# Three attention layers over eight cores: the value bias moves into the copy of the turned attention output, and the keys of tiles 16 and 17 are projected ahead

## The chip, the cores and the metric

The kernel runs on all eight cores of one Trainium2 chip. Each core works on its own 16 of the 128 sequences, with no traffic between cores. The metric is the device time of the slowest core in microseconds, the median of several executions.

## What is computed

`x` and `ctx` are 128 sequences of 64 rows with 128 features. Cut to what matters, the reference is three attention layers of 16 heads (8 features each) and a feed-forward layer:

```python
# layer 0: queries from x, keys and values from ctx, relu on all three, queries masked
q, k, v = relu(x @ Wq + bq), relu(ctx @ Wk + bk), relu(ctx @ Wv + bv)
h = norm(softmax(mask(q k^T / sqrt(8))) v + x) * gamma + beta
# layer 1
q, k, v = t @ wq + bq, t @ wk + bk, t @ wv + bv
t = norm(t + (softmax(q k^T / sqrt(8)) v) @ wo + bo) * g + b
# layer 2: queries from t, keys and values from the other stream, same form with its own weights
# feed-forward
out = norm(t + relu(t @ w1 + b1) @ w2 + b2) * g3 + b3
```

In the kernel layer 1 takes keys and values from the running state and layer 2 takes them from the context `ctx`. The value bias `bv` of layers 1 and 2 is constant over the keys, and the softmax weights of a row sum to one, so it may be added to the attention output instead of to the values: `(P v + bv) @ wo = (P v) @ wo + bv @ wo`.

## The kernel before

**Tiles.** A tile is two sequences (128 rows). A core has 8 tiles, and each goes through 3 attention layers, so there are 24 steps `Tile(0)` to `Tile(23)`; tiles 8 to 15 are layer 1, tiles 16 to 23 are layer 2. Below, "step i" is one pass of the loop `for i in range(1, FFN_AT)`, which every engine's program has; it is software-pipelined over several tiles.

**One step on TensorE (PE), in program order.** Turn the state of tile i+3 (from layer 1 on; L441). Project keys (L469), queries (L486) and values (L501) of tile i+2 into `proj_bank`. Turn the weighed values of tile i-2 back (L567). If i is in `AHEAD`, project the keys of a layer-2 tile ahead of time into `ot_bank` (L451). From layer 1 on, the output projection of tile i-3 (L587). Turn the first half of the shifted scores of tile i (L532). Scores of tile i+1 (L520). Weigh the values of tile i-1 (L553). Turn the attention output of tile i-2 (L578). Turn the second half of the scores of tile i (L532). Each engine waits only on semaphores and runs its own list in the order written.

**VectorE (DVE).** Per step: the row maxima of the scores (L945), the two halves of the subtraction (L953), then the reciprocal of the sums (L965), the residual (L990), the normalised output (L976) and the norm's moments (L1000, L1004). There is one set of score banks: the scores of tile i+1 are written only after both subtractions of tile i.

**ScalarE (ACT).** Per step: the exponential of the second half of tile i-1 (L806), the norm (L831), keys (L766), queries (L779), the turned input (L750), the exponential of the first half of tile i (L806), the values (L798), the copy of the weighed values (L817), the copy of an ahead projection (L771) where i is in `AHEAD`, and from layer 1 on the copy of the turned attention output (L824), which is directly ahead of the next exponential.

**GpSimd (POOL).** Spreads keys over heads (`Kx`, L1154), reciprocal roots (L1161, L1164), the scaled state plus the output-bias row (`bias`, L1181 and L1186).

**SyncE (SP).** One queue for all loads: first the early ones, then per tile from tile 2 on four small transfers that move the values `Vn` into `Vx` (L411), and ahead of some tiles' transfers one later load (`LATER`, L387 for the layer weights).

**The value bias before.** In steps 2 and 3 `project_b_v` multiplies the bias of layer 1 or 2 by the output weights (L647, it waits for the output weights), `copy_b_v` copies the result (L755), and `add_b_v` adds it to the output-bias row (L1212); `bias` of the first tile of layers 0 and 1 waits for that.

Of the kernel before, what the change touches and what calls it, by code (L numbers as in the profile page):

```python
# [17 lines left out]
P = 128  # L18
# [12 lines left out]
MASKED = -1e38  # L31
SLOTS = 4
MOVED_FROM = 2
AHEAD = {5: 18, 6: 19, 7: 20, 8: 21, 9: 22, 10: 23}
NORMS_ON_ACT = G - 6
FCH = FF // P
USED = (HP - 1) * 32 + 2 * VC
B_V_AT = (2, 3)
HIGH_AT, MIDDLE_AT, LOW_AT = 32, 64, 96
AT_ONCE_FROM = 4  # L40
ROOT_ON_ACT = 7
# [16 lines left out]
LOADS = [(1,), (2, 3), (4, 5, 6, 7)]  # L58
LOAD_OF = {t: n for n, tiles in enumerate(LOADS) for t in tiles}
X_HALF = TILES // 2  # L60
LATER = {3: "1", 4: "2", 6: "x", 8: "w_1", 10: "w_2"}


class Tile:
# [12 lines left out]
def build(nc, a, out):  # L77
    ctx = ExitStack()
    with ctx:
        def sb(name, shape, dt=F32):  # L80
            return ctx.enter_context(nc.sbuf_tensor(name, shape, dt))
# [4 lines left out]
        def sem(name):  # L86
            return ctx.enter_context(nc.semaphore(name))
# [22 lines left out]
        two_rows = sb("two_rows", [P, 1])  # L110
        part_rows = sb("part_rows", [P, 1])
        tile_of = sb("tile_of", [P, TILES], BF16)
        b_v_out = sb("b_v_out", [P, ATTN - 1, D])
        lay_bias = sb("lay_bias", [P, P])
        b_v_rows = sb("b_v_rows", [P, D])
        high = sb("high", [P, D], BF16)
# [73 lines left out]
        v_zeroed = sem("v_zeroed")  # L190
        v_ones = sem("v_ones")
        ot_zeroed = sem("ot_zeroed")
        b_v_projected = sem("b_v_projected")
        b_v_copied = sem("b_v_copied")
        shifts_added = sem("shifts_added")
        rows_ready = sem("rows_ready")
        part_rows_set = sem("part_rows_set")
        tile_of_set = sem("tile_of_set")
        part_rows_loaded = sem("part_rows_loaded")
# [154 lines left out]
        def wait_values(engine, n):  # L354

            engine.wait_ge(v_ready, n + 1)
# [77 lines left out]
        def _(pe):  # L434
# [9 lines left out]
            def project_ahead(g):  # L444
                n = ahead_of(g)
                if n == 0:
                    pe.wait_ge(w_later_loaded[g.layer - 1], 16)
                else:
                    pe.wait_ge(ahead_copied, n)
                pe.wait_ge(turned_loaded[LOAD_OF[g.tile]], 16)  # L450
                nc.tensor.matmul(ot_bank[:, F_IN_AT:F_IN_AT + P], w_of(g, 0), kv_in(g), start=True, stop=True)\  # L451
                    .then_inc(ahead_projected, 1)

# [125 lines left out]

            def project_out(g):  # L580

                pe.wait_ge(attn_copied, g.later() + 1)
                if g.n == G - 2:
                    pe.wait_ge(attn_ready, G)
                elif g.n == G - 1:
                    pe.wait_ge(an.z_ready, G - 1)
                nc.tensor.matmul(tail_bank[:, Y_AT:Y_AT + P], attnT[:, g.par, :], w_o[:, g.layer - 1, :],  # L587
                                 start=True, stop=True).then_inc(y_done, 1)
# [51 lines left out]
                                            start=(c == 0), stop=(c == FCH - 1))  # L640
                last.then_inc(f_y_done, 1)

            def project_b_v(n):

                pe.wait_ge(w_out_loaded, 16)
                wait_values(pe, B_V_AT[n] + 1)
                nc.tensor.matmul(proj_bank[:, IN_AT:IN_AT + P], b_v(n + 1).to_broadcast([P, P]),  # L647
                                 w_o[:, n, :], start=True, stop=True).then_inc(b_v_projected, 1)

            def warm_up(n):  # L650
                for _ in range(n):
                    nc.tensor.matmul(score_banks[:, 3, 0:P], one[:, :].to_broadcast([P, P]),
# [21 lines left out]
            for i in range(1, FFN_AT):  # L674
                if not exists(i + 3):
                    f_turn(0)
                elif Tile(i + 3).layer:
                    turn_inputs(Tile(i + 3))
                elif i in B_V_AT:
                    project_b_v(B_V_AT.index(i))  # L680
                project_keys(Tile(i + 2))
                project_queries(Tile(i + 2))
                project_values(Tile(i + 2))
                if exists(i - 2):
                    turn_back(Tile(i - 2))
                if i in AHEAD:
                    project_ahead(Tile(AHEAD[i]))
                if exists(i - 3) and Tile(i - 3).layer:
                    project_out(Tile(i - 3))
                turn_scores(Tile(i), 0)  # L690
                score(Tile(i + 1))
                weigh_values(Tile(i - 1))
                if exists(i - 2) and Tile(i - 2).layer:
                    turn_attn(Tile(i - 2))
                turn_scores(Tile(i), 1)
# [49 lines left out]
        def _(act):  # L745
# [4 lines left out]
                nc.scalar.activation(xcT[:, g.tile, 0, :], proj_bank[:, IN_AT:IN_AT + P], ACT.Identity,  # L750
                                     bias=norm_b(g.layer - 1), scale=norm_g(g.layer - 1)).then_inc(in_copied, 1)

            def copy_b_v(n):
                act.wait_ge(b_v_projected, n + 1)
                nc.scalar.activation(b_v_out[:, n, :], proj_bank[:, IN_AT:IN_AT + P], ACT.Copy).then_inc(b_v_copied, 1)  # L755

            def take_keys(g):
                if g.n < 3:
                    act.wait_ge(first_queries, g.n + 1)
# [60 lines left out]
            def copy_attn(g):  # L820
                act.wait_ge(attn_turned, g.later() + 1)
                if g.later() >= 2:
                    act.wait_ge(y_done, g.later() - 1)
                nc.scalar.activation(attnT[:, g.par, :], attn_t(g), ACT.Copy).then_inc(attn_copied, 1)  # L824

            def norm(g):

# [61 lines left out]
            for i in range(1, FFN_AT):  # L889
                exponentials(Tile(i - 1), 1)  # L890
                if exists(i - 4):
                    norm(Tile(i - 4))
                take_keys(Tile(i + 2))
                take_queries(Tile(i + 2))
                if not exists(i + 3):
                    f_copy(0)
                elif Tile(i + 3).layer:
                    copy_inputs(Tile(i + 3))
                elif i in B_V_AT:
                    copy_b_v(B_V_AT.index(i))  # L900
                exponentials(Tile(i), 0)
                take_values_to_move(Tile(i + 2))
                copy_ot(Tile(i - 1))
                if i in AHEAD:
                    take_ahead(Tile(AHEAD[i]))
                if exists(i - 2) and Tile(i - 2).layer:
                    copy_attn(Tile(i - 2))
# [233 lines left out]
        def _(pool):  # L1141
# [33 lines left out]

            def bias(g):

                if g.tile == 0 and g.layer < ATTN - 1:
                    pool.wait_ge(rows_ready, g.layer + 1)
                wait_normed(pool, g.n)  # L1180
                nc.gpsimd.tensor_tensor(an.scaled[:, g.par, :], state[:, g.tile, :], wide[:, R_G + g.layer, :], ALU.mult)\  # L1181
                    .then_inc(an.scaled_ready, 1)
                pool.wait_ge(an.scaled_ready, g.n + 1)
                if g.layer:
                    pool.wait_ge(an.z_ready, g.n + 1)
                nc.gpsimd.tensor_tensor(x_bias[:, g.tile, :], an.scaled[:, g.par, :], wide[:, R_OUT + g.layer, :], ALU.add)\  # L1186
                    .then_inc(x_biased, 1)

            def lay_bias_parts():
# [14 lines left out]
                nc.gpsimd.tensor_tensor(lay[row(LOW_AT), P:2 * P], rest[row(LOW_AT), :], middle[row(LOW_AT), :],  # L1204
                                        ALU.subtract).then_inc(parts_laid, 1)
                pool.wait_ge(parts_laid, 3)

            def add_b_v(n):
                pool.wait_ge(b_v_copied, n + 1)
                pool.wait_ge(shifts_added, 1)  # L1210
                row = wide[:, R_OUT + n, :]
                nc.gpsimd.tensor_tensor(row, row, b_v_out[:, n, :], ALU.add).then_inc(rows_ready, 1)  # L1212

            def add_shifts():
                pool.wait_ge(rows_loaded, 16)
# [33 lines left out]
            for i in range(1, G):  # L1249
# [6 lines left out]
                    shift_by(Tile(i - 3))  # L1256
                if exists(i + 2):
                    spread_keys(Tile(i + 2), (1,))
                if i - 1 in B_V_AT:
                    add_b_v(B_V_AT.index(i - 1))  # L1260
                if exists(i - 4):
                    bias(Tile(i - 4))

# [48 lines left out]
```

## Time and profile before

| | |
|---|---|
| median of 3 runs | 114.36 us (113.88 to 114.37) |
| profiled execution | 113.9 us, span of its slowest core 112.0 us, so 1.9 us lie outside the span |
| spans of the eight cores | 111.4 to 112.0 us, granted TensorE clock 0.991 to 0.997 |
| PE busy | 95% of the span |
| DVE busy | 87% |
| ACT and POOL busy | 74% each |

The table is read as averages: an engine that is busy 95% of the time is not thereby the one whose work sets the end in every step. The rows further down are from core 5, whose span is the longest.

### The profile page before, as it was taken

The numbers are of one execution on the slowest core, as the hardware profiler recorded it, in microseconds if no ns is written. First come the engines' busy times: TensorE is split into PE (matmuls) and PEld (weight loads), VectorE is DVE, ScalarE is ACT, GpSimd is POOL, SyncE is SP. The second block draws the span as 40 slices with busy tenths as digits, with TensorE's granted clock in tenths as the row PEclk, the third lists the DMA queues.
The fourth block names the chain that finished last, engine by engine and source line by source line (L and its number), as shares of the span: only waits on it lengthen the run. The fifth ranks groups of instructions, "written<-read, shape, count | busy, mean of one in ns | idle before, by whom it ended". The sixth has DMA issues, their size and how long they took to land.

```text
span 111.9 us, 4992 instructions; the slowest of 8 cores (111.4 to 112.0 us)
## 1 busy us (share of the span) xinstructions
PE 105.8 (95%) x1792; PEld 88.2 (79%) x1792; DVE 97.9 (87%) x248; ACT 83.2 (74%) x246; POOL 82.7 (74%) x201
## 2 busy tenths in 40 slices
PE   6979999999999999999999999999999999999940
PEld 6857698767987789877897777877779789999930
DVE  5466698999999999999999999999999974979992
ACT  1439856879888898788977788677886867778760
POOL 7018826679898989888988889888898424999850
PEclk9999999999999999999999999999999999999997
DMA  2799313314141151101001111000101000000021
GB/s 59 164 259 265 120 30 96 84 35 116 27 104 35 32 114 26 26 19 29 23 23 23 26 24 31 23 23 20 29 22 26 19 0 6 0 26 23 23 70 47
DMA packets 10255, 6.01 MB, mean 54 GB/s; under 512 B 7404, under 2 KB 9336, under 8 KB 10232
## 3 DMA queue, kind: packets, MB, share of 16 engines
q1 hardware_dynamic: 9936, 5.50, 19.3%
q8 instruction: 14, 0.23, 0.9%
q10 hardware_dynamic: 296, 0.21, 0.6%
q14 instruction: 9, 0.07, 0.3%
HBM read 3.55 MB, written 0.52 MB: 36 GB/s over the span
## 4 chain that ended last, share of the span: by engine, by line
PE 76%; DVE 8%; DMA 5%; POOL 4%; issue 3%; SPq 1%; DVEq 0%; POOLq 0%
PE pt_bank L532 21%; PE score_banks L520 13%; PE ot_bank L553 12%; DMA xcT<-turned 5%; PE proj_bank L501 4%; PE proj_bank L486 4%; PE tail_bank L567 4%; PE ot_bank L578 3%; PE proj_bank L469 3%; PE tail_bank L587 3%; DVE f_scaled L1016 2%; DVE f_stats L1000 2%; PE proj_bank L621 2%; PE proj_bank L441 2%; DVE state L1028 1%
## 5 line engine op out<-in xcount | busy, mean ns | idle before, releaser
L945 DVE TENSOR_REDUCE row_max<-score_banks 128x16 f32<-128x1024 f32 x24 | 29.3, 1222 | 3.8 <-PE score_banks L520 3.4
L953 DVE TENSOR_TENSOR shifted<-score_banks,row_max 128x512 f32<-128x512 f32 x48 | 30.9, 686 | 0.8
L806 ACT ACTIVATE PT<-pt_bank 128x512 f32<-128x512 f32 x48 | 29.1, 607 | 1.3 <-PE pt_bank L532 1.1
L532 PE MATMUL pt_bank<-ident,shifted 128*128 128x128 f32 x192 | 29.7, 277 | 0.0
L1154 POOL TENSOR_TENSOR Kx<-KT,own_head 128x256 f32<-128x256 f32 x34 | 20.7, 612 | 9.0 <-ACT KT L766 8.8
L532 PEld LDWEIGHTS pt_bank<-ident,shifted 128*128 128x128 f32 x192 | 21.5, 141 | 1.6 <-DVE shifted L953 0.4
L817 ACT ACTIVATE OT<-ot_bank 128x256 f32<-128x256 f32 x24 | 9.2, 384 | 13.9 <-PE ot_bank L553 13.6
L553 PEld LDWEIGHTS ot_bank<-PT,Vx 128*18 128x18 f32 x768 | 12.0, 114 | 8.8 <-DMA Vx<-Vn 6.9
L520 PE MATMUL score_banks<-Kx,QT 32*64 32x256 f32 x384 | 16.6, 398 | 0.7 <-DVE Kx L1042 0.5
L553 PE MATMUL ot_bank<-PT,Vx 128*18 128x64 f32 x768 | 15.8, 223 | 0.0
L1164 POOL TENSOR_TENSOR a_rstd<-a_var_eps,neg_half 128x1 f32<-128x1 f32 x24 | 13.6, 568 | 2.0
L1186 POOL TENSOR_TENSOR x_bias<-a_scaled,wide_rows 128x128 f32<-128x128 f32 x24 | 10.9, 455 | 1.9
L1161 POOL TENSOR_SCALAR a_var_eps<-a_mean_var 128x1 f32<-128x1 f32 x24 | 5.3, 222 | 8.4 <-DVE a_mean_var L1004 7.7
L1181 POOL TENSOR_TENSOR a_scaled<-state,wide_rows 128x128 f32<-128x128 f32 x24 | 10.9, 456 | 0.0
L520 PEld LDWEIGHTS score_banks<-Kx,QT 32*64 32x64 f32 x384 | 6.1, 129 | 5.0 <-ACT QT L779 4.2
L831 ACT ACTIVATE state<-a_z,a_shift,a_rstd 128x128 f32<-128x128 f32 x18 | 8.9, 496 | 0.0
L567 PE MATMUL tail_bank<-ident,OT 114*128 114x114 f32 x48 | 8.6, 261 | 0.0
L639 PE MATMUL score_banks<-w,hidT 128*128 128x128 f32 x64 | 8.3, 275 | 0.0
L965 DVE RECIPROCAL inv_sum<-tail_bank 128x16 f32<-128x16 f32 x24 | 6.0, 252 | 2.4 <-PE tail_bank L587 2.4
L779 ACT ACTIVATE QT<-proj_bank,with_w_k 128x128 f32<-128x128 f32 x21 | 7.8, 370 | 0.0
L639 PEld LDWEIGHTS score_banks<-w,hidT 128*128 128x128 f32 x64 | 7.7, 192 | 0.0
L750 ACT ACTIVATE xcT<-proj_bank,with_w_k 128x128 f32<-128x128 f32 x16 | 7.6, 473 | 0.0
(147 smaller groups left out, 221.6 us busy)
## 6 DMA issues: line engine op xcount, KB each, us to landing
Vx<-Vn SPq DMA_DIRECT2D x88, 18.0 KB, 1.8
wide_rows<-wide SPq DMA_DIRECT2D x1, 704.0 KB, 9.3
xcT<-turned SPq DMA_DIRECT2D x1, 512.0 KB, 8.1
state<-x SPq DMA_DIRECT2D x2, 256.0 KB, 5.6
w<-weights SPq DMA_DIRECT2D x2, 256.0 KB, 3.5
out<-state SPq DMA_DIRECT2D x8, 64.0 KB, 1.5
w_kqv<-weights SPq DMA_DIRECT2D x2, 192.0 KB, 2.7
xcT<-turned SPq DMA_DIRECT2D x1, 256.0 KB, 6.0
```

The source lines that it names most:

```text
L520: last = nc.tensor.matmul(score_banks[b * S:(b + 1) * S, r, 0:OWN * S], QT[strip, g.slot, b * S:(b + 1) * S], Kx[strip, g.par, b, :, :], s ...
L532: last = nc.tensor.transpose(pt_bank[:, c * P:(c + 1) * P], shifted[:, g.par, h, 2 * c:2 * c + 2, :], ident[:, :])
L553: last = nc.tensor.matmul(ot_bank[32 * c:32 * c + 2 * VC, h * P + b * S:h * P + (b + 1) * S], Vx[:, g.slot, b, :, :, h * HP + c], PT[:, g. ...
L567: last = nc.tensor.transpose(tail_bank[:, h * P:h * P + USED], OT[0:USED, g.par, h, :], ident[0:USED, 0:USED])
L639: last = nc.tensor.matmul(f_y(f), hidT[:, f % 2, c, :], w_2[:, c, :], start=(c == 0), stop=(c == FCH - 1))
L806: nc.scalar.activation(PT[:, g.par, h, :, :].rearrange("p c q -> p (c q)"), pt_bank[:, :], ACT.Exp, scale=SCALE).then_inc(pt_ready[h], 1)
L945: nc.vector.tensor_reduce(row_max[:, g.par, :, :].rearrange("p g (r h) -> p (g r) h", h=OWN), every, AX.X, ALU.max).then_inc(max_ready, 1)
L953: nc.vector.tensor_tensor(shifted[:, g.par, h, :, :].rearrange("p (r h) k -> p r h k", h=OWN), scores(h), top.to_broadcast([P, 2, OWN, S]) ...
L1154: last = nc.gpsimd.tensor_tensor(Kx[:, g.par, b, :, :], keys, own, ALU.mult)
L1164: nc.gpsimd.tensor_tensor(t.rstd[:, slot:slot + 1], t.var_eps[:, slot:slot + 1], neg_half[:, :], ALU.pow)\
L1181: nc.gpsimd.tensor_tensor(an.scaled[:, g.par, :], state[:, g.tile, :], wide[:, R_G + g.layer, :], ALU.mult)\
L1186: nc.gpsimd.tensor_tensor(x_bias[:, g.tile, :], an.scaled[:, g.par, :], wide[:, R_OUT + g.layer, :], ALU.add)\
```

## The change

The value bias of layers 1 and 2 is now the bias operand of the copy of the turned attention output (L824 before): its 128 features lie on partitions there. The matmul, the copy, the addition and their waits of steps 2 and 3 are gone. The wait for the output weights moves to the first output projection. The keys of tiles 16 and 17 are projected ahead in steps 3 and 4, so that the key weights of layer 2 are loaded sooner: that load moves from ahead of tile 4's value transfers to ahead of tile 2's. The first projection ahead has tile 0's context as input, which arrives with the first load, so its wait for a later load is dropped.

```diff
-AHEAD = {5: 18, 6: 19, 7: 20, 8: 21, 9: 22, 10: 23}
+AHEAD = {3: 16, 4: 17, 5: 18, 6: 19, 7: 20, 8: 21, 9: 22, 10: 23}
-B_V_AT = (2, 3)
-LATER = {3: "1", 4: "2", 6: "x", 8: "w_1", 10: "w_2"}
+LATER = {2: "2", 3: "1", 6: "x", 8: "w_1", 10: "w_2"}
...
-                pe.wait_ge(turned_loaded[LOAD_OF[g.tile]], 16)
+                if g.tile:
+                    pe.wait_ge(turned_loaded[LOAD_OF[g.tile]], 16)
...
             def project_out(g):
 
+                if g.n == TILES:
+                    pe.wait_ge(w_out_loaded, 16)
...
-            def project_b_v(n):
-
-                pe.wait_ge(w_out_loaded, 16)
-                wait_values(pe, B_V_AT[n] + 1)
-                nc.tensor.matmul(proj_bank[:, IN_AT:IN_AT + P], b_v(n + 1).to_broadcast([P, P]),
-                                 w_o[:, n, :], start=True, stop=True).then_inc(b_v_projected, 1)
...
-            def copy_b_v(n):
-                act.wait_ge(b_v_projected, n + 1)
-                nc.scalar.activation(b_v_out[:, n, :], proj_bank[:, IN_AT:IN_AT + P], ACT.Copy).then_inc(b_v_copied, 1)
...
-                nc.scalar.activation(attnT[:, g.par, :], attn_t(g), ACT.Copy).then_inc(attn_copied, 1)
+                nc.scalar.activation(attnT[:, g.par, :], attn_t(g), ACT.Identity, bias=b_v(g.layer))\
+                    .then_inc(attn_copied, 1)
...
-                if g.tile == 0 and g.layer < ATTN - 1:
-                    pool.wait_ge(rows_ready, g.layer + 1)
+                if g.n == 0:
+                    pool.wait_ge(shifts_added, 1)
...
-            def add_b_v(n):
-                pool.wait_ge(b_v_copied, n + 1)
-                pool.wait_ge(shifts_added, 1)
-                row = wide[:, R_OUT + n, :]
-                nc.gpsimd.tensor_tensor(row, row, b_v_out[:, n, :], ALU.add).then_inc(rows_ready, 1)
```

How the rows move. On PE, step 3 of the program before (L647 is the bias product, L469 the keys of tile 5, L532 the turn of tile 3's scores):

```order
L647 MATMUL proj_bank<-w_o,with_w_k 128x128
L469 MATMUL proj_bank<-xcT,with_w_k 128x128
L477 MATMUL proj_bank<-lay,tile_of 128x256
L486 MATMUL proj_bank<-xcT,with_w_q 128x128
L501 MATMUL proj_bank<-w_v,xcT 128x128
L567 MATMUL tail_bank<-ident,OT 128x114 x2
L532 MATMUL pt_bank<-ident,shifted 128x128 x4
```

And the same step of the changed program, where L447 is the projection of tile 16's keys:

```order
L465 MATMUL proj_bank<-xcT,with_w_k 128x128
L473 MATMUL proj_bank<-lay,tile_of 128x256
L482 MATMUL proj_bank<-xcT,with_w_q 128x128
L497 MATMUL proj_bank<-w_v,xcT 128x128
L563 MATMUL tail_bank<-ident,OT 128x114 x2
L447 MATMUL ot_bank<-with_w_k,w_kqv 128x128
L528 MATMUL pt_bank<-ident,shifted 128x128 x4
```

One matmul has gone from the head of the step and one has come in ahead of the turn of the scores. Step 4 gets such a row too, and step 2 loses its bias product.

On SP, the changed program around the moved load (L382 are the two loads of layer weights, L406 the value transfers, four for each tile from tile 2 on):

```order
L415 DMA w_o<-weights 128x256
L416 DMA wide_rows<-wide 128x1408
L382 DMA w_kqv<-weights 128x384
L406 DMA Vx<-Vn 64x72 x4
L382 DMA w_kqv<-weights 128x384
L406 DMA Vx<-Vn 64x72 x12
L386 DMA state<-x 128x512
```

Layer 2's weights now stand ahead of tile 2's transfers; before, both loads stood behind them, one ahead of tile 3's and one ahead of tile 4's.

## Rows read from the trace of the kernel before

**Rows 1.** Timeline of step 4: start us, duration us, engine, line, operation
```profile
21.01 1.23 DVE L945 TENSOR_REDUCE row_max<-score_banks 128x16 f32<-128x1024 f32 x1
22.27 1.29 DVE L953 TENSOR_TENSOR shifted<-score_banks,row_max 128x512 f32<-128x512 f32 x2
23.02 0.66 PE L532 MATMUL pt_bank<-ident,shifted 128*128 128x128 f32 x4
23.71 0.69 PE L520 MATMUL score_banks<-Kx,QT 32*64 32x256 f32 x16
24.49 1.23 DVE L945 TENSOR_REDUCE row_max<-score_banks 128x16 f32<-128x1024 f32 x1
```
**Rows 2.** Timeline of DVE: row maxima of tiles 11, 12, 16, 17 and 18
```profile
45.46 1.23 DVE L945 TENSOR_REDUCE row_max<-score_banks 128x16 f32<-128x1024 f32 x1
49.09 1.23 DVE L945 TENSOR_REDUCE row_max<-score_banks 128x16 f32<-128x1024 f32 x1
63.30 1.23 DVE L945 TENSOR_REDUCE row_max<-score_banks 128x16 f32<-128x1024 f32 x1
66.90 1.19 DVE L945 TENSOR_REDUCE row_max<-score_banks 128x16 f32<-128x1024 f32 x1
70.34 1.23 DVE L945 TENSOR_REDUCE row_max<-score_banks 128x16 f32<-128x1024 f32 x1
```
**Rows 3.** Chain that ended last, step 14: start us, us, what
```profile
57.48 0.22 PE proj_bank L469 x2
```
**Rows 4.** Timeline of step 5, which has a projection ahead (L451)
```profile
26.50 0.40 PE L451 MATMUL ot_bank<-xcT,w_kqv 128*128 128x128 f32 x2
26.73 0.60 PE L532 MATMUL pt_bank<-ident,shifted 128*128 128x128 f32 x4
27.27 0.69 PE L520 MATMUL score_banks<-Kx,QT 32*64 32x256 f32 x16
```
**Rows 5.** Two lines by themselves: durations ns min/median/max, first and last start
```profile
L824 ACT ACTIVATE attnT<-ot_bank x16: 272/272/279, 46.8 to 98.2; 128x128 f32<-128x128 f32 x16
L771 ACT ACTIVATE KT_ahead<-ot_bank,with_w_k x6: 360/361/362, 28.9 to 46.6; 128x128 f32<-128x128 f32 x6
```
**Rows 6.** Timeline of steps 10 and 11: ACT copies, exponential, and PE behind it
```profile
46.58 0.36 ACT L771 ACTIVATE KT_ahead<-ot_bank,with_w_k 128x128 f32<-128x128 f32 x1
46.83 0.28 ACT L824 ACTIVATE attnT<-ot_bank 128x128 f32<-128x128 f32 x1
46.99 0.61 ACT L806 ACTIVATE PT<-pt_bank 128x512 f32<-128x512 f32 x1
47.37 0.30 PEld L587 LDWEIGHTS tail_bank<-w_o,attnT 128*128 128x128 f32 x2
47.71 0.42 PEld L532 LDWEIGHTS pt_bank<-ident,shifted 128*128 128x128 f32 x4
48.30 0.69 PE L520 MATMUL score_banks<-Kx,QT 32*64 32x256 f32 x16
```
**Rows 7.** Timeline of step 14: exponential of tile 13's second half, and PE
```profile
57.46 0.61 ACT L806 ACTIVATE PT<-pt_bank 128x512 f32<-128x512 f32 x1
58.09 0.30 PEld L587 LDWEIGHTS tail_bank<-w_o,attnT 128*128 128x128 f32 x2
58.31 0.47 PEld L532 LDWEIGHTS pt_bank<-ident,shifted 128*128 128x128 f32 x4
```
**Rows 8.** L817 alone, 43 to 64 us: who ended its idle time, us, times
```profile
  PE ot_bank L553: 3.0, 5
```
**Rows 9.** DMA view: load of layer weights, KB each, median us to landing
```profile
w_kqv<-weights SPq DMA_DIRECT2D x2, 192.0 KB, 2.8
```
**Rows 10.** Tile 2's last value transfer, and ACT's next write of that buffer
```profile
L411 SPq DMA_DIRECT2D Vx<-Vn x1: 1312/1312/1312, 13.7 to 13.7; - x1
DMA to landing us min/median/max: 2.5/2.5/2.5
...
17.33 0.30 ACT L798 ACTIVATE Vn<-proj_bank 128x128 f32<-128x128 f32 x1
```

More of the change, by code:

```diff
@@ L112, in build @@
         tile_of = sb("tile_of", [P, TILES], BF16)
-        b_v_out = sb("b_v_out", [P, ATTN - 1, D])
         lay_bias = sb("lay_bias", [P, P])
@@ L192, in build @@
         ot_zeroed = sem("ot_zeroed")
-        b_v_projected = sem("b_v_projected")
-        b_v_copied = sem("b_v_copied")
         shifts_added = sem("shifts_added")
-        rows_ready = sem("rows_ready")
         part_rows_set = sem("part_rows_set")
@@ L678, in _ @@
                     turn_inputs(Tile(i + 3))
-                elif i in B_V_AT:
-                    project_b_v(B_V_AT.index(i))
                 project_keys(Tile(i + 2))
@@ L898, in _ @@
                     copy_inputs(Tile(i + 3))
-                elif i in B_V_AT:
-                    copy_b_v(B_V_AT.index(i))
                 exponentials(Tile(i), 0)
@@ L1258, in _ @@
                     spread_keys(Tile(i + 2), (1,))
-                if i - 1 in B_V_AT:
-                    add_b_v(B_V_AT.index(i - 1))
                 if exists(i - 4):
```

## The prediction

> **What bounds the kernel now.** The page first: PE is busy 95% of the span and DVE 87%, which alone would say that every matmul taken away is time won. The timeline of one step in the middle shows something else [rows 1]. The row maxima start at 21.01, the two subtractions at 22.27 and end at 23.56, the next scores start at 23.71 and the next maxima at 24.49. These four pieces form a closed loop, because there is one set of score banks: maxima and subtractions must be over before the next scores may be written, and the scores before the next maxima. The loop takes 24.49 - 21.01 = 3.48 us and no engine's other work is in it. In the gap that the scores leave, DVE does its other five small operations, so it has no rest either. 3.48 us is the floor of a step.
>
> The second view is the row of maxima over the whole run, since the distance between two of them is the length of a step [rows 2]. Tile 11 to 12 takes 3.63 us, tiles 12 to 16 take 14.21 us or 3.55 each, 16 to 17 takes 3.60, 17 to 18 takes 3.44. The steps not listed stand at 3.48 like that of [rows 1], but for tile 5 to 6, a tenth longer, and the one in which the feed-forward work begins. So in layer 1, where a step has both a key projection and an output projection, PE is a little over the floor: 0.07 us in each of four steps, 0.15 in the first. Over tiles 11 to 18 the excess over the floor is 0.15 + 4 x 0.07 + 0.12 - 0.04 = 0.51 us. That is the whole stock from which PE relief in this region can win, and the change touches only part of it.
>
> **The change, part by part.**
>
> *Keys of tiles 16 and 17 leave steps 14 and 15.* Each is a key projection of 0.22 us on PE's path [rows 3]. These steps are 0.07 over the floor, so that is what each can give back: -0.14 us. The other 0.15 of each 0.22 becomes idle time of PE, as in the steps of layer 2, which have no key projection and stand at 3.48. Bounds: nothing, if the overshoot merely shifts, and -0.14 - 0.12 + 0.04 = -0.22 if the transition at tiles 16 to 18 goes too. I take -0.14, since that transition (3.60, then 3.44) follows the first step without keys and will most likely follow it in its new place.
>
> *They come in at steps 3 and 4.* Step 3 loses a bias product of the same form (two passes of 128x128) and gains the projection, so its sum is nought. Step 4 gains 0.23 us ahead of the turn of the scores: that is the distance from the projection to the turn in step 5 [rows 4]. In step 4 the turn starts at 23.02, right behind the first half of the subtraction, which is over near 22.27 + 0.65, and the scores follow 0.69 later because they wait for the second half; back to back they would follow after 27.27 - 26.73 = 0.54 [rows 1, 4]. So at least 0.15 of the 0.23 lies in time in which PE waits, and the turn's own wait hides more. Cost between 0 and 0.08, taken as 0. Step 2 loses its bias product, which lay in waiting time as well: 0.
>
> *The bias operand.* The copy of the turned attention output takes 272 ns, sixteen times; the same shape out of the same bank with a bias column takes 361 ns [rows 5]. The neighbours show the same in the spacing of starts: 0.25 us behind the one with a bias, 0.16 behind the one without [rows 6]. So each of sixteen copies delays what follows on ACT by 0.09 us, and what follows is the exponential of the second half of the scores, for whose completion PE's turn of the next tile waits (one `pt_bank`). All sixteen exposed would be 16 x 0.09 = +1.44 us, all hidden 0.
>
> The Trainium skill ("ScalarE: Activation LUTs", section "What ACT_TABLE_LOAD costs") states about 93 ns for each pointer operand; by that figure alone, charged sixteen times, the sum would be 1.5 us. The trace's 89 ns agrees in size, and what decides is where it is exposed, which only rows can tell.
>
> Where is it exposed? In step 11 it is, now: the copy ahead and the attention copy both stand before the exponential, which runs from 46.99 to 47.60; PE loads weights for the output projection at 47.37, and would be 0.22 us later at the turn (as from 58.09 to 58.31 in step 14), at 47.59, but starts it at 47.71, that is 0.11 after the exponential's end [rows 6, 7]. This is what makes that step 3.63 and not 3.55. With the bias the exponential ends 0.09 later and the turn and the scores behind it too: +0.09. In steps 12 to 15 the exponential ends at 57.46 + 0.61 = 58.07, PE arrives at 58.31; with the same 0.11 between them 0.13 is left, more than 0.09 [rows 7]. In layer 2's steps PE arrives sooner but waits for the subtraction. The delay does not add up from step to step: ACT idles 3.0 us in five of these steps, 0.6 each, ahead of the next copy of weighed values [rows 8]. In the last stage both copies stand where ACT has idled some tenths, and the chain is PE and then DVE: 0. So +0.09, bounds 0.09 to 1.44.
>
> *ACT, POOL, waits.* Two copies without a bias leave ACT and two of 0.36 [rows 5] come in, at the place where step 5 has one too. Two additions of the row leave POOL, which is busy 74% and is in no step's loop. The wait for the output weights moves to the first output projection in step 11, at 47.37 [rows 6], long after all early loads. Cost of the three: 0.
>
> *The load.* Layer 2's weights, 192 KB, now stand ahead of tile 2's value transfers. The last of these is issued at 13.7, so the load is issued before, and with the 2.8 us that such a load takes [rows 9] it is there by 16.5; step 3 needs it one step ahead of 23.02, at 19.5 [rows 1]. Its issue costs SP about what a transfer's does, while SP still waits for the values. What does it do to the transfers behind it? The last lands at 13.7 + 2.5 = 16.2, and ACT, the first to wait for it, writes the buffer at 17.33 [rows 10]: 1.1 us are spare. The load takes 0.3 us more than that small transfer (2.8 against 2.5), the nearest row for its own length; the upper bound is its whole 2.8. I take 0.3, hidden: 0. In its old place SP gets ahead.
>
> Sum: -0.14 + 0.09 = -0.05 us. From the profiled 113.9 us (span 112.0 and 1.9 around it) that is 113.85; this execution lies at the low end of the runs shown (113.88 to 114.37), so against their median of 114.36 I say 114.3.
>
> **The rivals.**
>
> 1. *PE's busy share is right after all.* Then every matmul counts: two bias products and two key projections off the path, 4 x 0.22 = 0.88, less 2 x 0.23 for those that come in, and the 0.08 of the transition with it: -0.50. If the 0.15 of step 11 went as well it would be -0.65, or 113.7. For it: 95%. Against: steps in which PE has 0.22 less to do stand at 3.48, not at 3.33.
>
> 2. *Slower: the exponential takes over.* If the time between the exponential's end and PE's turn is really 0.15 or the copy's spacing grows to 0.14, the spare 0.13 of steps 12 to 15 is gone. From that point on each step pays up to 0.09: 5 x 0.09 - 0.14 = +0.31; if the steps of layer 2 pay too, 16 x 0.09 - 0.14 = +1.30, or 115.7. It decides (over 0.5%, 0.57 us) if eight or more of the sixteen are exposed. Against: PE waits for DVE in layer 2.
>
> 3. *Slower: the load delays the value transfers.* It stands in front of them in one queue, and an issue there already takes 1312 ns [rows 10]. If the whole 2.8 us falls on the last transfer, it lands at 19.0 and ACT is 1.7 late; an idle time like that of [rows 8] takes up 0.6, and 1.1 are left: 115.5. It decides past a delay of 1.1 + 0.6 + 0.57 = 2.3 us.
>
> The Trainium skill ("DMA: Bandwidth & Descriptors", section "Queues, rings and completion order") says that an engine consumes descriptors of a ring in order, which puts the whole load ahead of the transfers; by that rule this rival is on from the start, and its size is between the 0.3 and the 2.8 above.
>
> 4. *The key projections give nothing*, since the overshoot only moves to another step: +0.09, 114.45.
>
> **How the numbers follow.** Main forecast 0.54, rival 4 0.14, rival 1 0.14, rival 2 0.12, rival 3 0.06. Within 0.5%, 0.57 us, is about what a measurement of this kernel can tell from no change. The main case and rival 4 lie inside it. Of rival 1 I put 0.10 beyond it, of rival 2 0.06 (eight copies exposed or more), of rival 3 0.05; the runs' own spread of 0.25 to either side adds 0.02 each way. Faster 0.12, same 0.75, slower 0.13. Range 113.7 to 114.9: the lower end is rival 1, the upper one is rival 2 with five steps (+0.31) and the spread of the runs.
>
> **What would show it.** In the profile after: maxima of tiles 14 to 16 at 3.48 apart, tile 11 to 12 at 3.72, tile 4 to 5 still 3.48, the copies of the turned attention at 361 ns, the transition of 3.60 and 3.44 two tiles sooner, tile 2's last transfer landed by 17, the ends of ACT's exponentials in steps 12 and 13 still ahead of PE. Wrong if steps 12 and 13 grow over 3.60, if any step of layer 2 leaves 3.48, or if ACT's values of tile 4 wait for a DMA.

## The result and the profile after

The changed kernel takes 114.97 us (median of 22 runs, 114.64 to 116.31) against 114.28 for the kernel before on the same chip (22 runs, 113.83 to 115.53): ratio 1.0068, 95% interval 1.0052 to 1.0084. It is slower, by about 0.7 us. Its profiled execution took 115.09 us, against 113.9 before. All medians, ranges and ratios here and below are of executions in the chip's faster state; in its slower one the time is some per cent longer, whatever the kernel.

The view of the cores comes first. It gives, for each core, the time from its first to its last instruction (cores 5 to 7, at 111.8 and 111.9 us, are left out):

```profile
core 0: 112.4 us, clock 0.992
core 1: 111.9 us, clock 0.991
core 2: 111.9 us, clock 0.993
core 3: 111.9 us, clock 0.997
core 4: 112.3 us, clock 1.000
```

The longest is 112.4 us. Of the 1.19 us between the two profiled executions, 0.4 is in the longest span and about 0.8 in none: 115.09 - 112.4 = 2.7 us lie outside, where the kernel before has 1.9. Over all runs it is plainer still (the runs of before meant here are those beside the experiments below). The median span of a core is 112.0 us in the changed kernel and 112.0 in the kernel before in four of its five comparisons (112.4 in one), and the median of device time less the longest span is 2.58 us (2.15 to 2.85) after and 1.81 to 1.93 before. **The loss is not in the kernel's work**, but in the time outside the span, which grew by about 0.7 us.

Inside the span the steps went nearly as forecast. This is the timeline of DVE on core 3 (start us, duration us): the row maxima of tiles 11 to 18, which answer to [rows 2]. The steps between them are the same on all eight cores to within 0.02 us.

```profile
45.30 1.23 DVE L929 TENSOR_REDUCE row_max<-score_banks 128x16 f32<-128x1024 f32 x1
49.03 1.23 DVE L929 TENSOR_REDUCE row_max<-score_banks 128x16 f32<-128x1024 f32 x1 [0.18 <-PE score_banks L516]
52.58 1.22 DVE L929 TENSOR_REDUCE row_max<-score_banks 128x16 f32<-128x1024 f32 x1
56.14 1.23 DVE L929 TENSOR_REDUCE row_max<-score_banks 128x16 f32<-128x1024 f32 x1
59.62 1.23 DVE L929 TENSOR_REDUCE row_max<-score_banks 128x16 f32<-128x1024 f32 x1
63.10 1.23 DVE L929 TENSOR_REDUCE row_max<-score_banks 128x16 f32<-128x1024 f32 x1
66.69 1.19 DVE L929 TENSOR_REDUCE row_max<-score_banks 128x16 f32<-128x1024 f32 x1
70.14 1.22 DVE L929 TENSOR_REDUCE row_max<-score_banks 128x16 f32<-128x1024 f32 x1
```

Tile 11 to 12 takes 3.73 us (3.63 before), tiles 14 to 16 take 3.48 each (3.55 before): 0.10 lost and 0.14 gained. The transition of 3.59 and 3.45 still stands at tiles 16 to 18, where it stood.

The first half of step 11, from the timeline of the same core, answers to [rows 6]:

```profile
46.42 0.36 ACT L756 ACTIVATE KT_ahead<-ot_bank,with_w_k 128x128 f32<-128x128 f32 x1
46.67 0.37 ACT L809 ACTIVATE attnT<-ot_bank,with_w_k 128x128 f32<-128x128 f32 x1
46.92 0.61 ACT L791 ACTIVATE PT<-pt_bank 128x512 f32<-128x512 f32 x1
47.65 0.42 PEld L528 LDWEIGHTS pt_bank<-ident,shifted 128*128 128x128 f32 x4
```

The exponential starts 0.25 us behind the copy with a bias (0.16 before), and so 1.62 us behind the row maxima at 45.30; before it was 46.99 - 45.46 = 1.53. The turn starts 0.12 after its end, as it did (0.11). The line of all sixteen copies, from the view of one line (durations ns min/median/max), answers to [rows 5]:

```profile
L809 ACT ACTIVATE attnT<-ot_bank,with_w_k x16: 362/362/371, 46.7 to 98.0; 128x128 f32<-128x128 f32 x16
```

So the search moves to what lies behind the last instruction. The page shows nothing there, but the DMA view takes a window beyond the span. Here it is from 112 to 116 us, 40 slices of 0.1 us, first the kernel before on core 2 (span 111.9), the core whose fetch ended last:

```profile
GB/s 0 0 0 0 0 0 0 0 164 0 0 0 0 0 0 0 0 0 0 0 0 0 0 0 0 0 0 0 0 0 0 0 0 0 0 0 0 0 0 0
DMA packets 1, 0.02 MB, mean 4 GB/s; under 512 B 0, under 2 KB 0, under 8 KB 0
## 3 DMA queue, kind: packets, MB, share of 16 engines
q8 instruction: 1, 0.02, 2.1%
```

Then the changed kernel on core 0 (span 112.4):

```profile
GB/s 0 0 0 0 0 0 0 0 0 0 0 0 0 0 0 0 0 0 0 0 0 164 0 0 0 0 0 0 0 0 0 0 0 0 0 0 0 0 0 0
...
q8 instruction: 1, 0.02, 1.9%
```

One packet of 16 KB stands alone there, of the kind "instruction": a block of some engine's program, fetched while the engines run the code that ends the program (the end code, below). Before it starts in slice 8, at 112.8 us, and takes 2.1% of 4 us times 16 engines, 1.34 us, so it ends at 114.2. After it starts in slice 21, at 114.1, and ends at 115.4, since the unrounded record says 1.24 us for it. Device time is 113.9 and 115.09: in both cases 0.31 us less than the end of the fetch. The change made this fetch come 1.8 us behind the last instruction in place of 0.9.

### The profile page after: what moved, and what is told of

It is laid out like the page before. It is cut to its first block, busy times and chain, and to the rows that moved or that the text cites. A ratio compares the mean times of both kernels' runs of the same rounds, so it can differ in the third digit from the quotient of the medians.

```text
span 112.4 us, 4979 instructions; the slowest of 8 cores (111.8 to 112.4 us)
## 1 busy us (share of the span) xinstructions
PE 105.9 (94%) x1788; PEld 87.9 (78%) x1788; DVE 97.8 (87%) x248; ACT 84.1 (75%) x244; POOL 82.2 (73%) x199
## 3 DMA queue, kind: packets, MB, share of 16 engines
HBM read 3.55 MB, written 0.52 MB: 36 GB/s over the span
## 4 chain that ended last, share of the span: by engine, by line
PE 76%; DVE 8%; DMA 6%; POOL 4%; issue 3%; SPq 1%; DVEq 0%; POOLq 0%
PE pt_bank L528 21%; PE score_banks L516 13%; PE ot_bank L549 12%; DMA xcT<-turned 6%; PE proj_bank L497 4%; PE proj_bank L482 4%; PE tail_bank L563 4%; PE ot_bank L574 3%; PE tail_bank L585 3%; PE proj_bank L465 3%; DVE f_scaled L1000 2%; PE ot_bank L447 2%; DVE f_stats L984 2%; PE proj_bank L619 2%; PE proj_bank L436 2%
## 5 line engine op out<-in xcount | busy, mean ns | idle before, releaser
L1138 POOL TENSOR_TENSOR Kx<-KT,own_head 128x256 f32<-128x256 f32 x30 | 18.3, 614 | 9.7 <-ACT KT L751 9.5
L516 PE MATMUL score_banks<-Kx,QT 32*64 32x256 f32 x384 | 16.6, 398 | 0.6 <-DVE Kx L1026 0.5
L1138 POOL TENSOR_TENSOR Kx<-KT_ahead,own_head 128x256 f32<-128x256 f32 x16 | 9.8, 614 | 0.0
L817 ACT ACTIVATE state<-a_z,a_shift,a_rstd 128x128 f32<-128x128 f32 x18 | 8.9, 495 | 0.0
```

Of the source, the lines that this page charges most:

```text
L516: last = nc.tensor.matmul(score_banks[b * S:(b + 1) * S, r, 0:OWN * S], QT[strip, g.slot, b * S:(b + 1) * S], Kx[strip, g.par, b, :, :], s ...
L1138: last = nc.gpsimd.tensor_tensor(Kx[:, g.par, b, :, :], keys, own, ALU.mult)
```

## The experiments

Five groups of kernels (e1 to e3, e4 to e7, e8 to e11, e12 to e15, e16 to e18) each ran beside the kernel before on one chip. In the first two groups single cores now and then had a step up to tile 12 that was over 1 us longer (5.32 us for 3.48 at the first in e1, 4.77 for 3.64 behind tile 11 in e6), with the change and without it. That widens the ratios, so the time outside the span is read beside them. The time outside and the ratio in the table are of the same runs. "Late" is a last fetch of instructions 1.6 us or more behind the span, "early" one at 0.9 to 1.55, "inside" one in the last 9 us of the span, "none" no fetch after 97 us; counted over the eight cores of the profiled execution. A core with "none" shows 14 such fetches where the others show 15; whether the fifteenth never comes, or comes after what the profile records, is not shown. TensorE's records are its matmuls, weight loads and waits; kernels with waits behind its last matmul show one record more than the instructions added.

| kernel | TensorE records | outside, us, median (range) | last fetch on 8 cores | ratio to before, 95% |
|---|---|---|---|---|
| before | 3824 | 1.81 to 1.93 | 8 early | 1 |
| after | 3818 | 2.58 (2.15 to 2.85) | 5 late, 3 none | 1.0068 [1.0052, 1.0084] |
| e1 bias part alone | 3815 | 1.89 (1.74 to 2.71) | 5 inside, 3 early | 1.005 [1.0004, 1.0096] |
| e2 keys and loads alone | 3827 | 1.83 (1.78 to 2.13) | 8 early | 0.9995 [0.9942, 1.0049] |
| e3 after, names kept | 3818 | 2.53 (2.41 to 2.88) | 6 late, 2 none | 1.001 [0.9965, 1.0054] |
| e4 after, TensorE +6 at the start | 3824 | 2.33 (1.69 to 2.83) | 4 late, 4 none | 1.0033 [0.9994, 1.0073] |
| e5 after, TensorE less one warm-up | 3816 | 2.52 (1.86 to 2.70) | 5 late, 1 none, 2 inside | 1.0017 [0.9977, 1.0058] |
| e6 before, TensorE -2 | 3822 | 1.97 (1.69 to 2.19) | 7 early, 1 inside | 1.0026 [0.9997, 1.0056] |
| e7 after, GpSimd +5 | 3818 | 2.49 (1.82 to 2.78) | 5 late, 3 none | 1.0031 [0.9996, 1.0066] |
| e8 after, three engines +13 | 3824 | 2.05 (1.68 to 2.66) | 4 late, 1 early, 3 inside | 1.0072 [1.0045, 1.01] |
| e9 after, TensorE +16 at the start | 3834 | 2.41 (1.91 to 2.66) | 3 late, 3 none, 1 early, 1 inside | 1.0041 [1.0024, 1.0058] |
| e10 after, TensorE +32 at the start | 3850 | 2.57 (2.36 to 2.75) | 2 late, 1 early, 5 inside | 1.0236 [1.0195, 1.0277] |
| e11 before, TensorE +249 | 4073 | 1.90 (1.71 to 2.03) | 8 early | 1.2296 [1.2262, 1.233] |
| e12 after without keys ahead | 3815 | 2.22 (1.68 to 2.69) | 7 inside, 1 none | 1.0028 [1.0, 1.0055] |
| e13 after with key 17 alone | 3817 | 2.49 (2.34 to 2.87) | 6 late, 2 none | 1.0052 [1.0036, 1.0068] |
| e14 e2 with the operand | 3827 | 2.67 (2.02 to 2.77) | 5 late, 1 early, 2 none | 1.0062 [1.0044, 1.008] |
| e15 after, +24 at TensorE's end | 3843 | 1.74 (1.68 to 1.76) | 8 inside | 1.0019 [0.9993, 1.0044] |
| e16 key 17 alone, +24 at the end | 3851 | 1.73 (1.67 to 1.77) | 8 inside | 0.9974 [0.9946, 1.0003] |
| e17 before, +24 at the end | 3849 | 1.72 (1.68 to 1.75) | 8 inside | 0.9997 [0.9959, 1.0036] |
| e18 after, +6 at the end | 3825 | 1.74 (1.68 to 1.77) | 8 inside | 1.0 [0.997, 1.003] |

**Which half?** e1 is the bias part alone: the change's hunks on the value bias, with `AHEAD` and `LATER` as before. e2 is the rest of the diff alone. e3 is the changed kernel with these lines put back, used by nothing:

```
+        b_v_out = sb("b_v_out", [P, ATTN - 1, D])
+        b_v_projected = sem("b_v_projected")
+        b_v_copied = sem("b_v_copied")
+        rows_ready = sem("rows_ready")
```

> The bias part alone: bias operand on the attention copy, no bias products, copies and row additions; keys of tiles 16 and 17 and the loads stand as in the kernel before. In the changed kernel's profile the steps add up to -0.05 us against before, while 2.7 us lie outside the span instead of 1.9. Theory O (the loss lies outside the span and comes with the bias part): +0.6 to +0.7 us, 2.6 us outside the span, steps: tile 11 to 12 at 3.72, tiles 12 to 16 at 3.55. Theory A (it comes with the ahead part, through the moved load or the start): +0.1 us, 1.9 us outside. Theory S (the bias operand costs inside the steps): +0.7 us with the span longer by that and 1.9 outside.

> The ahead part alone: keys of tiles 16 and 17 projected in steps 3 and 4, layer 2's weights loaded ahead of tile 2's transfers; bias products, copies and row additions kept. Theory O with the bias part: -0.14 to 0 us and 1.9 us outside the span. Theory A: +0.6 us, 2.6 outside or a first step longer by 0.5 on the slowest core. The steps: tiles 14 to 16 at 3.48, tile 11 to 12 at 3.63.

> The changed kernel with the three unused semaphores and the unused on-chip tile of the kernel before still allocated, in the same places, so that all other semaphore numbers and addresses are those of before. Theory L (semaphore numbers or addresses set the time outside the span or the landing of the early loads): back to 114.3 us or just below, 1.9 outside. Otherwise (instructions set it): 115.0 us, 2.6 outside.

The keys and loads alone do not have the long end: 1.83 at the median, 2.13 at most. The bias part alone has it in some executions: its median is 1.89, but 3 of its 10 lie at 2.38 to 2.71. Both together have it nearly always (20 of the changed kernel's 22 runs lie above 2.3), and names and addresses have nothing to do with it (e3: 2.53). In the steps e1 showed 3.73 in step 11 and 3.55 in steps 14 and 15. e2 brought something that had not been forecast, in the timeline of DVE on its slowest core, the maxima of tiles 3, 4 and 5:

```profile
17.64 1.22 DVE L946 TENSOR_REDUCE row_max<-score_banks 128x16 f32<-128x1024 f32 x1 [0.43 <-PE score_banks L521]
21.32 1.22 DVE L946 TENSOR_REDUCE row_max<-score_banks 128x16 f32<-128x1024 f32 x1 [0.21 <-PE score_banks L521]
24.80 1.22 DVE L946 TENSOR_REDUCE row_max<-score_banks 128x16 f32<-128x1024 f32 x1
```

Step 3 takes 3.68 us there, on all eight cores, and 3.48 in the changed kernel. A projection ahead beside the bias product costs 0.20, and the removal of the product makes the place for it: in the steps the two edits belong together.

**Is it the length of a stream?** TensorE's stream had become six records shorter (two products of four records gone, two waits more), GpSimd's five, ScalarE's two. These kernels fill up or shorten one stream at its start with waits that are long met:

```
             warm_up(28)
+            for _ in range(12):
+                pe.wait_ge(one_set, 1)
```

This is e4, whose 12 waits become 6 instructions; e9 has 32 waits in this place (16 instructions) and e10 has 64 (32). e5 has `warm_up(27)`. e6 is the kernel before with `warm_up(26)` and four waits; a warm-up product turned out to be two records and not four, so it is two records shorter and not six, and e5 two and not four. e7 has ten waits, five instructions, behind GpSimd's `pool.wait_ge(consts_set, 4)`.

> The changed kernel with 12 waits more on a semaphore that is long set, behind TensorE's first 28 warm-up matmuls; they become 6 instructions, so TensorE's stream is as long as before the change (3824 records for 3818). Theory F (the length of TensorE's stream decides where its last block of instructions is fetched in the code that ends the program): the time outside the longest core's span goes back from 2.6 to 1.8 us, the span stays 111.9 to 112.4, device time 0.7 to 0.8 below the changed kernel. Rival G (GpSimd's stream, 255 records before and 250 now, decides): 2.6 outside, time as the changed kernel. Rival V (the value bias or the order of loads itself does it): 2.6 outside too.

> The changed kernel with 27 warm-up matmuls for 28 ahead of the first keys, 4 records of TensorE fewer (3814). Theory F, if the last boundary then lies behind the end of the stream, as in the run of the bias alone (3815 records, 1.9 outside): 1.8 to 1.9 outside, device time 0.7 below the changed kernel. If instead a shorter stream only moves the fetch later, 2.6 or more outside. Rivals G and V: 2.6 outside. The span is unchanged in all, unless the load of the first keys is not what the matmuls behind it wait for, then 0.2 less.

> The kernel before, none of the change in it, with 26 warm-up matmuls for 28 and 4 waits more that become 2 instructions: 6 records of TensorE fewer, 3818 as in the changed kernel. Theory F: 2.6 outside the span, device time 0.7 to 0.8 above the kernel before, with a span unchanged at 112. Rivals G and V: 1.8 outside, time as before.

> The changed kernel with 10 waits more on GpSimd behind its first fills; they become 5 instructions, so GpSimd's stream is as long as before the change, and TensorE's stays 3818. Theory F: 2.6 outside, time as the changed kernel. Rival G: 1.8 outside, 0.7 to 0.8 below the changed kernel. Rival V: 2.6.

Theory F fell in this form: with TensorE's stream as long as before no core went back to an early fetch. Rival G fell with e7. But e4 showed by chance what counts. In its profiled execution core 1 was the longest, 113.69 us, and had no fetch behind its span. This is its DMA view from 113 to 117 us:

```profile
DMA packets 0, 0.00 MB, mean 0 GB/s; under 512 B 0, under 2 KB 0, under 8 KB 0
```

Only 1.87 us lay outside, though four shorter cores had late fetches; the last of these (core 5) was over 115.58 us after its core's start. The end code of core 1 was over after 115.75, later than that. So the late fetch itself costs, and only where it is the last thing to be over; the end code is not longer by it.

e8 adds to e4 and e7 four waits (two instructions) on ScalarE behind `act.wait_ge(lay_zeroed, 3)`, and e11 adds 498 waits to the kernel before in e4's place.

> The changed kernel with waits that are long met at the start of three engines, so that each engine's stream has as many instructions as before the change: 6 more on TensorE, 5 on GpSimd, 2 on ScalarE. Theory L (the lengths of the streams together decide where the last block of instructions is fetched): 1.8 outside the span, the last fetch 0.9 to 1.0 us behind the span on all cores, as in the kernel before. Rival C (not the lengths but what the streams hold or when their engines run decides): 2.5 outside, the last fetch at 1.75 to 1.9, as in the changed kernel. Span 112.0 to 112.4 in both.

> The changed kernel with 16 instructions more on TensorE alone (32 waits that are long met, behind the first warm-up matmuls): 3834 records, 10 more than before the change. Theory L: the boundary is met 16 instructions sooner, so that the last fetch comes at +0.9 to 1.0 or sooner and 1.8 is outside the span. Rival C: 2.5 outside. Span longer by under 0.3.

> The same with 32 instructions more on TensorE (64 waits), 3850 records. Theory L: the last boundary is then met within the span or right at its end, 1.7 to 1.8 outside. Rival C: 2.5 outside. Span longer by up to 0.5, if the first keys are then what waits.

> The kernel before, none of the change in it, with 249 instructions more on TensorE at its start (498 waits that are long met). A block of instructions is 16 KB; on the traces one is fetched for every 256 records of TensorE (13 fetches between records 493 and 3824). 249 more is one block less 7, which puts the last boundary as late against the end as in the changed kernel. Theory L: 2.5 outside the span, the last fetch at +1.75 to 1.9. Rival C: 1.8 outside, fetch at +0.9 to 1.0. The span itself is longer by what 249 instructions take TensorE's queue, an estimate of 2 to 8 us, which tells nothing here: the time outside is what is read.

Theory L (the lengths of the streams) fell too. e8 has every stream at its old length, and yet four of its cores are late; in e9 and e10 some cores had the fetch inside (one and five) and some kept it late (three and two); e11 is early on all cores where theory L has it late. The length alone does not decide, on any engine.

**Which edits together, and is it TensorE's stream?** e12 has `AHEAD` as before in the changed kernel, e13 has it without `3: 16`. e14 is e2 with this line, so that the value bias of layers 1 and 2 enters twice:

```
-                nc.scalar.activation(attnT[:, g.par, :], attn_t(g), ACT.Copy).then_inc(attn_copied, 1)
+                nc.scalar.activation(attnT[:, g.par, :], attn_t(g), ACT.Identity, bias=b_v(g.layer)).then_inc(attn_copied, 1)
```

e15 is the changed kernel with waits behind TensorE's last matmul, where it has nothing left to do:

```
             f_down(7)
+            for _ in range(48):
+                pe.wait_ge(one_set, 1)
```

> The changed kernel without the two keys ahead (the bias operand, the removed code and the new order of loads stay). Theory K (the late fetch needs the keys ahead beside the bias part): 1.8 to 1.9 outside the span and fetches at +0.9 to +1.0 or within the span, as with the bias alone. Theory W (it needs the new order of loads beside the bias part): 2.5 outside, fetches at +1.75 to 1.9. Steps 14 and 15 at 3.55 again, which is 0.14 us more in the span.

> The changed kernel with the keys of tile 17 ahead but not those of tile 16: one of steps 14 and 15 is at 3.55 and one at 3.48. Theory K: between, cores of both kinds, 1.9 to 2.6 outside; theory W: 2.5 outside on all.

> Both keys ahead and the bias operand, with the old projection, copy and sum of the value bias kept (so that the value bias of layers 1 and 2 enters twice): the streams are as in the run of the keys ahead alone, but for the operand. Theory O (the operand, the 0.09 us in step 11 and what it moves in time): 2.5 outside. Theory R (the removed code of TensorE, ScalarE and GpSimd): 1.8 outside, fetches at +0.9 to +1.0 on all cores. Step 11 to 12 at 3.72 in both.

> The changed kernel with 48 waits, 24 instructions, behind TensorE's last matmul; TensorE has nothing more to do there. In the run with 32 more at the start the span grew by 2.0 us, 0.06 for each, so these take 1.5 us, and TensorE's last matmul ends some 3.4 us ahead of the end: the span is unchanged at 112. Theory E (TensorE's stream meets the boundary in the end code, and its last instructions are late to ask for it): the boundary is then met ahead of the end of the span, no fetch behind it, 1.8 outside. If TensorE's stream is not what is fetched: 2.5 outside.

e15 settles whose fetch it is. Nothing but TensorE's last instructions differs from the changed kernel, and 1.74 us lie outside in place of 2.58. (e11 agrees: with 249 instructions more on TensorE every core has 16 fetches of this queue for 15.) The DMA view of its core 0 from 107 to 111 us, slices of 0.1, has the fetch among the output's packets (slice 21, 109.1 us, ahead of the end of the span at 112.9):

```profile
GB/s 0 0 0 0 0 0 0 0 0 0 0 108 317 210 21 0 184 312 154 5 0 164 0 0 0 0 0 164 307 144 15 10 0 10 5 0 0 0 0 0
...
q8 instruction: 1, 0.02, 1.4%
```

and the window from 113 to 116 us has nothing at all:

```profile
DMA packets 0, 0.00 MB, mean 0 GB/s; under 512 B 0, under 2 KB 0, under 8 KB 0
```

e14 decides for theory O: e2 and e14 differ in the operand alone, and 1.83 becomes 2.67. The removed code is not needed for it. e13 says that one key ahead is enough beside the bias part: all six runs lie at 2.34 or more, which is where theory W had them. e12, which has no key ahead, lies between the theories: its profile shows no late fetch, as theory K has it, but 5 of its 10 runs lie at 2.34 to 2.69. So, as far as the time outside tells, the bias part brings the late fetch in part of the executions, and with a key ahead beside it in nearly all. No kernel has the operand alone. Without the operand 1 of 120 runs of the kernel before lies above 2.3, and none of e2, e6 and e11.

**The place or the number, and what the change is worth without its end.** e18 has 12 waits in e15's place, e17 has the 48 in the kernel before, e16 is the kernel before with `AHEAD = {4: 17, 5: 18, ...}`, the loads in the new order and the 48.

> The kernel before with the keys of tile 17 ahead alone (and the loads in the changed kernel's order), the old sum of the value bias, and 24 instructions behind TensorE's last matmul. Theory E: one of steps 14 and 15 at 3.48 for 3.55 (0.07 less), step 11 at 3.63 as before, step 3 at 3.48, and 1.74 outside for 1.84: 0.17 us below the kernel before, 0.5 to 0.8 below the changed one. Rival T (the chip's noise of the first tile, up to 0.5 us, swallows it): not to be told from before.

> The kernel before, none of the change in it, with 24 instructions behind TensorE's last matmul. Theory E: the last fetch comes within the span on all cores and 1.74 is outside for 1.84, so 0.1 us below the kernel before; no pattern of late barriers (+0.48 to +0.52) at the end. If the fetch at +0.9 to +1.0 is another one, it stays, and so do 1.84.

> The changed kernel with 6 instructions (12 waits) behind TensorE's last matmul for 24; the same number as in the run with 6 more at the start. If the place decides: fetches within the span on most cores and 1.75 to 2.0 outside. If the number decides: as with 6 at the start, 2.3 to 2.5 outside.

The place decides. Six instructions at the start left 2.33 us outside and no fetch inside; six at the end leave 1.74, with the fetch inside the span on all eight cores (slice 18 below, 108.8 us). This is core 7 of e18, the longest (112.6 us), from 107 to 111:

```profile
GB/s 0 0 0 0 0 0 0 82 256 231 82 10 138 271 185 56 0 0 164 0 0 0 0 118 271 175 51 0 0 0 0 5 5 10 5 10 5 0 0 0
...
q8 instruction: 1, 0.02, 2.1%
```

With an end like this the changed kernel is not to be told from the kernel before (e18: 1.0, interval 0.997 to 1.003; the changed kernel's own interval begins at 1.0052), and the kernel before loses its early fetch too: 1.72 outside for 1.93. With the same end both kernels have a ratio of 1.0 (e17: 0.9997), so a gain of 0.05 us in the steps is neither shown nor excluded. e16 has the lowest median of all, 114.09 us against 114.30 on the same chip, but its interval, 0.9946 to 1.0003, reaches 1, and e17 without the key is at 114.24. That it is faster than the kernel before is not shown.

## Why the prediction was wrong

Measured was +0.7 us, with -0.05 forecast; 114.97 lies above the range, and slower by over 0.5% had 0.13.

- **The step that failed** is the last one of the sum: "From the profiled 113.9 us (span 112.0 and 1.9 around it) that is 113.85". It took the 1.9 us around the span as a constant of the program. In it two things run side by side, the end code and the last fetch of a block of TensorE's instructions, and the later one counts. In all twenty profiled executions device time can be read off the records: in thirteen, device time is 0.31 or 0.32 us less than the moment at which the last fetch of any core is over; in the other seven it is 0.19 or 0.20 less than the last semaphore event of the end code. The kernel before stands at 114.21 - 0.31, the changed one at 115.40 - 0.31; by its end code alone, over at 114.45, the changed one would stand at 114.26, so its late fetch cost 0.83 us.
- *Keys leave steps 14 and 15, -0.14.* Right: 3.48 and 3.48. That the transition of 3.60 and 3.44 would come two tiles sooner was wrong: it stayed. It had no term in the sum.
- *Keys in steps 3 and 4, 0.* Right, and e2 and e14 show on what it rests. Where the bias product stays, step 3 pays 0.20.
- *The bias operand, +0.09 in step 11 and nowhere else.* Right, 3.63 to 3.73, in every kernel with the operand. Steps 12 and 13 kept 3.55, and layer 2 its 3.48. The copies take 362 ns. But the operand has a second effect that no row of before shows: it brings the late fetch beside keys ahead (e2 against e14), and together with the removed code, without a key, in part of the executions (e1, e12).
- *Load, waits, ACT, POOL, 0.* Right as far as the steps tell: none of steps 2 to 4 is longer, and tile 2's last value transfer has landed by 16.6 us on every core, as the prediction's limit of 17 wants.
- *The rivals.* None of the four named this. Rivals 1 and 4 fell with steps 14 and 15, rivals 2 and 3 with the steps that did not grow. The main case and all four rivals were ways in which the span could change, and the span of the median core did not. That the steps came out close to -0.05 (0.10 lost, 0.14 gained) did not save the forecast of the time.

Shown is that the fetch is TensorE's, that it sets the end when it is late, and that instructions behind its last matmul move it. **Open** is why the operand moves it, and why a key ahead makes that surer. The lengths of the streams do not explain it (e8, e11). That it is something in the timing is a guess, for which it speaks that the cores of one kernel, and its executions, differ among themselves; the trace has no record of when TensorE asks for a block.

The Trainium skill ("Runtime: NRT & Kernel Launch", section "Instruction fetch mechanics") says that the sequencer fetches the next block of 16 KiB, 256 instructions, by itself while it runs the current one, and that crossing into it costs little and is mostly hidden. The size agrees with the trace: packets of 16 KB, and on core 3 of the kernel before 13 fetches between records 493 and 3824 of TensorE, one for 256 on the average. The small cost holds within the span, where no step shows them. Behind it there is no work left to hide a fetch, and in the changed kernel it costs the 0.83 us above. The measurement decides here.

## What to carry to other kernels

Subtract the longest span from the device time before explaining a difference, and read the DMA view some microseconds past the end. A change of 0.7 us can lie there and say nothing about the work that the edit adds or takes away: here it belongs to the moment at which the last block of instructions is fetched. When a small gain in the steps comes with a loss outside them, a few waits that are long met, behind the last matmul of TensorE, are a cheap way to tell the two apart, and here they also took the loss away.

## What the runs showed that was not expected

- Waits that are long met are not always free for TensorE. At its start 16 instructions left the median core's span as it was (111.9 us for 112.0), 32 made it 1.95 us longer (113.95), 249 made it 26 us longer. Behind the last matmul 24 left it at 111.9 to 112.2 us.
- With the fetch inside the span the time outside varies by 0.1 us at most from run to run (1.67 to 1.77 in e15 to e18), in the changed kernel by 0.7 (2.15 to 2.85).
- The end code has three courses. In the records of its semaphores the first barrier (a point at which the engines wait for each other) begins 0.24 us behind the span on every core of the changed kernel, and at 0.48 or 0.52 on every core of the kernel before. The last event is at 1.91 to 2.01 with a fetch inside, at 1.99 to 2.02 in the kernel before and at 2.05 to 2.07 in the changed kernel, with a late fetch or none. In the profiled executions the late fetch outlasts its core's end code by up to 1.1 us (e13, core 3).
- The longest core need not be the one that sets the time: in the kernel before core 5 is the longest (112.0 us), but the fetch that is over last is core 2's (span 111.9), 114.21 us after its start.
